# Image 0's statistics in one group average about a pivot, five loads, and a head-first start of the convolution

**Trace summary.** One profiled execution on the slowest core, in us unless ns is written; L12 is line 12 of the kernel. 1 busy time (PEld: TensorE's weight loads), 2 busy tenths in 40 slices (PEclk: granted clock), 3 DMA queues, 4 the chain that ended last, 5 costly groups with the idle time before them and its releaser, 6 DMA issues.

```text
span 102.8 us, 1977 instructions; the slowest of 8 cores (101.2 to 102.8 us)
## 1 busy us (share of the span) xinstructions
PE 86.5 (84%) x551; PEld 54.2 (53%) x551; DVE 85.6 (83%) x152; ACT 70.7 (69%) x91; POOL 17.2 (17%) x32
## 2 busy tenths in 40 slices
PE   0029796899799988699999999999999689999950
PEld 0029665755555644455565555655555345555840
DVE  3354963799999999999999999992899999997650
ACT  2355443697999789999999959964992953206530
POOL 5988590200000200000200000084000000000000
PEclk9999999999999999999999999999999999999997
DMA  1979999997003000002103002103430003770466
GB/s 18 271 212 302 336 317 312 360 324 278 10 3 156 0 0 0 6 0 89 70 0 156 6 0 90 66 0 159 157 156 3 0 6 156 312 312 0 163 251 217
DMA packets 3322, 13.56 MB, mean 132 GB/s; under 512 B 368, under 2 KB 880, under 8 KB 2928
## 3 DMA queue, kind: packets, MB, share of 16 engines
q1 hardware_dynamic: 3312, 13.44, 37.9%
HBM read 7.01 MB, written 6.42 MB: 131 GB/s over the span
## 4 chain that ended last, share of the span: by engine, by line
PE 46%; issue 14%; DVE 13%; ACT 10%; DMA 7%; POOLq 3%; DVEq 1%; SPq 1%; POOL 1%; ACTq 0%
PE ps L1031 30%; PE ps L1058 12%; DMA xt<-in_x 7%; POOLq L88 3%; ACT ps L474 3%; DVE frest L696 2%; PE ps L956 2%; ACT unused L425 1%; ACT fhead L468 1%; DVE xt L769 1%; PE ps L944 1%; PE ps L967 1%; ACT branch L489 1%; ACT xn L460 1%; DVE rest L299 1%
## 5 line engine op out<-in xcount | busy, mean ns | idle before, releaser
L1031 PE MATMUL ps<-head,wT 128*128 128x392 f16 (+2 forms) x153 | 47.8, 321 | 2.3 <-DVE rest L299 1.1
L1031 PE MATMUL ps<-rest,wT 128*128 128x392 f16 (+2 forms) x153 | 47.7, 321 | 0.0
L1058 PE MATMUL ps<-fhead,wF 128*128 128x392 f16 x72 | 23.8, 331 | 1.6 <-DVE frest L696 1.6
L1058 PE MATMUL ps<-frest,wF 128*128 128x392 f16 x72 | 23.8, 331 | 0.0
L1031 PEld LDWEIGHTS ps<-head,wT 128*128 128x128 f16 x153 | 15.0, 98 | 12.1 <-issue 2.8
L1031 PEld LDWEIGHTS ps<-rest,wT 128*128 128x128 f16 x153 | 14.9, 97 | 9.2
L474 ACT ACTIVATE ps<-ps,ybias,yscale 128x392 f32<-128x392 f32 (+2 forms) x17 | 10.7, 630 | 10.7 <-PE ps L1031 10.7
L696 DVE SCALAR_TENSOR_TENSOR frest<-form,scale,fhead 128x784 f16<-128x784 f32 x12 | 12.3, 1037 | 2.1 <-ACT fhead L468 2.1
L391 POOL TENSOR_TENSOR scale<-gvar,power 128x1 f32<-128x1 f32 x4 | 5.1, 1276 | 50.0 <-ACT gvar L431 47.3
L468 ACT ACTIVATE fhead<-form,scale 128x784 f16<-128x784 f32 x12 | 11.4, 957 | 2.1 <-DVE form L677 1.9
L949 PE MATMUL ps<-ident 128*128 128x128 f16 x58 | 6.2, 294 | 7.2 <-ACT ws L495 7.2
(11 more groups left out here) (95 smaller groups left out, 104.4 us busy)
## 6 DMA issues: line engine op xcount, KB each, us to landing
xt<-in_x SPq DMA_DIRECT2D x3, 1568.0 KB, 17.9
out<-xt SPq DMA_DIRECT2D x4, 784.0 KB, 3.5
out<-xt SPq DMA_DIRECT2D x7, 392.0 KB, 2.4
xt<-in_x SPq DMA_DIRECT2D x2, 392.0 KB, 8.1
xt<-in_x SPq DMA_DIRECT2D x1, 588.0 KB, 7.3
packed<-in_weights SPq DMA_DIRECT2D x1, 290.0 KB, 2.8
packed<-in_weights SPq DMA_DIRECT2D x1, 288.0 KB, 3.4
xt<-in_x SPq DMA_DIRECT2D x1, 196.0 KB, 9.0
```

The costliest lines, as they stand in the source:

```text
L1031: ins = pe.matmul(piece_psum(i, k), wT[:, tap, :], part[:, b, at + dy:at + dy + hi - lo, dx:dx + W], start=(tap == 0 and part is head), st ...
L1058: ins = pe.matmul(to, wF[:, dx, slot, :], part[:, i % RING, slot_rows(slot), dx:dx + W], start=(dx == 0 and part is fhead), stop=(dx == 2 ...
```

**Old kernel.**

| | us |
|---|---|
| time, median of 3 runs (lowest to highest) | 103.82 (103.55 to 104.31) |
| time of the profiled execution | 104.45 |
| its span, slowest of 8 cores (all cores) | 102.8 (101.2 to 102.8) |
| TensorE busy (share) | 86.5 (84%) |
| VectorE busy (share) | 85.6 (83%) |
| ScalarE busy (share) | 70.7 (69%) |
| GpSimd busy (share) | 17.2 (17%) |
| DMA moved | 13.56 MB |
| first convolution matmul starts | 20.79 |
| last convolution matmul ends, about | 99.1 |

**Computes.**

```python
# x: (32, 128, 56, 56) f32; w: (128, 128, 3, 3); per output channel gamma, beta, mean, var
def _gn(v, G=32, eps=1e-05):
    g = v.reshape(B_, G, C_ // G, H_, W_)
    m = jnp.mean(g, axis=(2, 3, 4), keepdims=True)
    s = jnp.var(g, axis=(2, 3, 4), keepdims=True)
    return ((g - m) / jnp.sqrt(s + eps)).reshape(v.shape)
...
fact = gamma * rsqrt(var + EPS)
ws = w * fact[:, None, None, None]
delta = max(abs(ws), axis=(1, 2, 3), keepdims=True) / QMAX
wq = quant(ws, delta)                  # round, clip to -128..127, times delta
y = conv_3x3_padded(_gn(x), wq) + bias_q[None, :, None, None]
x = x + where(y >= 0, y, 0.125 * y)
```

**Change tried.** Image 0 comes in five loads of 1, 2, 2, 2 and 1 eighths instead of four of 3, 2, 2 and 1. A group mean over the first three eighths is the pivot; the whole mean's distance from it and the square about it are averaged in one matmul of three columns. The first edge's head is written straight from the image, and its two pieces take all nine taps of the head ahead of those of the rest. Four of the six combined filters are made on TensorE (nine products of 512 columns instead of eighteen of 384), two by ScalarE from `wT`; these products stand behind the group average, one third of them behind the first piece. The lists of steps of TensorE, VectorE, ScalarE and the stores are put in another order throughout.

```diff
-    LOADS = (3, 2, 2, 1)
+    LOADS = (1, 2, 2, 2, 1)
+    PART = 3
...
-                act.activation(wF[:, dx, :, :].rearrange("p (g f) c -> p g (f c)", g=2), ps[:, at:at + 2, 0:3 * P],
+                act.activation(wF[:, dx, 0:MIXED, :].rearrange("p f c -> p (f c)"), ps[:, at, 0:MIXED * P],
                                ACT.Copy).then_inc(wF_ok, 1)
+            def end_filters():
+                act.wait_ge(wT_ok, 3)
+                for n, (dy, times) in enumerate(END_TAPS):
+                    act.activation(wF[:, :, MIXED + n, :], wT[:, 3 * dy:3 * dy + 3, :], ACT.Copy, scale=times).then_inc(wF_ok, 1)
...
+            def early_pivot():
+                dve.wait_ge(bn_ok, PART)
+                dve.bn_aggr(partial[:, :], stats[:, 0:PART, :].rearrange("p b s -> p (b s)")).then_inc(part_ok, 1)
+            def keep_pivot():
+                dve.wait_ge(pivot_done, 1)
+                dve.tensor_scalar(pivot[:, :], ps[:, 7, 3:4], -1.0, None, ALU.mult).then_inc(pivot_ok, 1)
             def first_image_spread():
-                gmean = ps[:, 7, 0:1]
+                dve.wait_ge(chan_ok, 1)
+                dve.wait_ge(pivot_ok, 1)
+                dve.tensor_scalar(spread[:, 0:1], chan[:, 0:1], pivot[:, :], 1.0 / LIFT, ALU.add, ALU.mult).then_inc(dev_ok, 1)
+                dve.tensor_scalar(spread[:, 2:3], chan[:, 0:1], pivot[:, :], -1.0 / LIFT, ALU.add, ALU.mult).then_inc(dev_ok, 1)
+                dve.tensor_scalar(within[:, :], chan[:, 1:2], LIFT ** -2, GN_EPS * LIFT ** -2, ALU.mult, ALU.add).then_inc(dev_ok, 1)
+                dve.wait_ge(dev_ok, 3)
+                dve.tensor_scalar(spread[:, 1:2], spread[:, 0:1], spread[:, 0:1], within[:, :], ALU.mult, ALU.add).then_inc(spread_ok, 1)
+            def first_image_scale():
+                away, square, back = ps[:, 7, 0:1], ps[:, 7, 1:2], ps[:, 7, 2:3]
                 dve.wait_ge(gmean_done, 1)
-                dve.tensor_tensor(dev[:, :], chan[:, 0:1], gmean, ALU.subtract).then_inc(dev_ok, 1)
...
-                dve.tensor_scalar(spread[:, :], dev[:, :], dev[:, :], chan[:, 1:2], ALU.mult, ALU.add).then_inc(spread_ok, 1)
-            def first_image_variance():
-                dve.wait_ge(gvar_done, 1)
...
+                dve.tensor_scalar(gvar[:, 0, :], away, back, square, ALU.mult, ALU.add).then_inc(gvar_ok, 1)
+                dve.tensor_scalar(centre[:, 0, :], away, -LIFT, pivot[:, :], ALU.mult, ALU.add).then_inc(centre_ok, 1)
...
             for n, (r0, r1) in enumerate(EARLY):
-                centred(r0, r1, piece).then_inc(early_xn, 1)
+                centred(r0, r1, edge_words(head, TOP)[:, r0:r1, :]).then_inc(early_head, 1)
+                centred(r0, r1, pixels).then_inc(early_xn, 1)
...
-                dve.tensor_copy(edge_words(head, TOP)[:, r0:r1, :], piece.rearrange("p (r w) -> p r w", w=W)).then_inc(early_head, 1)
...
             centre_bottom()
+            rest_bottom()
+            form_three(0)
             lower(0)
-            take_steps(dve, 1)
             form_one(0)
             add_direct(0, 0)
-            rest_bottom()
             form_two(0)
-            form_three(0)
+            take_steps(dve, 1)
             forms_ends(0)
             form_four(0)
+            form_rest(0, 0)
...
-            warm(44)
+            warm(36)
+            pe.wait_ge(average_ok, 3)
+            pe.wait_ge(part_ok, 1)
+            group_average(ps[:, 7, 3:4], partial[:, 0:1], pivot_done)
+            warm(12)
             pe.wait_ge(wq_ok, 2)
...
-            form_weights(0)
...
-            group_average(ps[:, 7, 0:1], chan[:, 0:1], gmean_done)
-            warm(4)
-            pe.wait_ge(centre_ok, 2)
+            warm(6)
+            pe.wait_ge(pivot_ok, 1)
+            pe.wait_ge(dev_ok, 3)
             pe.wait_ge(spread_ok, 1)
-            group_average(ps[:, 7, 1:2], spread[:, :], gvar_done)
-            pe.wait_ge(wT_ok, 3)
-            form_weights(1)
-            form_weights(2)
-            warm(10)
+            group_average(ps[:, 7, 0:3], spread[:, :], gmean_done)
...
                 if e == 0:
                     pe.wait_ge(early_head, k + 1)
-                    pe.wait_ge(early_rest, k + 1)
...
+                order = [(tap, part) for tap in range(TAPS) for part in (head, rest)]
+                if e == 0:
+                    order.sort(key=lambda entry: entry[1] is rest)
...
+            form_weights(0)
+            form_weights(1)
             direct(0, 0)
+            form_weights(2)
             direct(0, 1)
             mean(1)
             direct(0, 2)
-            direct(0, 3)
-            mean_square(1)
             forms(0, 0)
             mean(2)
             forms(0, 1)
+            direct(0, 3)
+            mean_square(1)
             forms(0, 2)
```

More of the change, by code:

```diff
@@ L34 @@
 TOP, BOTTOM = 0, 1
-FORM_TAPS = ((-4.0, -4.0, -4.0), (-4.0, 4.0, -4.0), (1.0, 2.0, 4.0), (1.0, -2.0, 4.0), (6.0, 0.0, 0.0), (0.0, 0.0, 24.0))
+MIXED = 4
+FORM_TAPS = ((-4.0, -4.0, -4.0), (-4.0, 4.0, -4.0), (1.0, 2.0, 4.0), (1.0, -2.0, 4.0))
+END_TAPS = ((0, 6.0), (2, 24.0))
 FORM_BANK = (0, 2, 1, 3, 4, 5)
@@ L117, in conv_block @@
         chan = sb("chan", [P, 2])
-        dev = sb("dev", [P, 1])
-        spread = sb("spread", [P, 1])
+        partial = sb("partial", [P, 2])
+        pivot = sb("pivot", [P, 1])
+        within = sb("within", [P, 1])
+        spread = sb("spread", [P, 3])
         centre = sb("centre", [P, B, 1])
@@ L138, in conv_block @@
         ident = sb("ident", [P, P], F16)
-        combine = sb("combine", [P, 3, FORMS, P], F16)
+        combine = sb("combine", [P, 3, MIXED, P], F16)
         eps = sb("eps", [P, 1])
@@ L186, in conv_block @@
         small_ok = sem("small_ok")
+        part_ok = sem("part_ok")
+        pivot_done = sem("pivot_done")
+        pivot_ok = sem("pivot_ok")
         gmean_done = sem("gmean_done")
@@ L294, in subtract_head @@
             e = edge_no(i, b)
+            if eng is nc.gpsimd:
+                eng.wait_ge(minus_ok, 2 * i)
             eng.wait_ge(xn_ok, e - 1)
@@ L306, in take_steps @@
             else:
-                for landed in x0_in[:3]:
+                for landed in x0_in[:4]:
                     eng.wait_ge(landed, 16)
@@ L351, in _ @@
             store_edge(2, BOTTOM)
-            store_set(2)
             store_set(1)
             store_edge(3, TOP)
+            store_set(2)
             store_set(3)
@@ L428, in variance @@
             def variance(i):
-                act.wait_ge(gvar_done, i + 1)
+                act.wait_ge(gvar_done, i)
                 act.activation(gvar[:, i, :], ps[:, SQUARE_BANK, 0:1], ACT.Identity, scale=LIFT ** -2,
@@ L533, in _ @@
             sums(2)
+            form_head(0, 0)
+            end_filters()
+            form_head(0, 1)
+            centres(1)
             affine(0, 1)
-            centres(1)
-            form_head(0, 0)
             squares(1)
-            affine(0, 2)
-            form_head(0, 1)
-            variance(1)
+            evict(0)
             form_head(0, 2)
             centres(2)
+            affine(0, 2)
+            variance(1)
+            affine(0, 3)
             group_shift(1)
+            edge_head(1, TOP)
+            normalise(1, TOP)
+            squares(2)
             form_head(1, 0)
-            edge_head(1, TOP)
-            evict(0)
-            normalise(1, TOP)
+            edge_head(1, BOTTOM)
+            normalise(1, BOTTOM)
+            affine(1, 0)
             sums(3)
-            affine(0, 3)
-            squares(2)
             form_head(1, 1)
-            normalise(1, BOTTOM)
             variance(2)
-            edge_head(1, BOTTOM)
-            form_head(1, 2)
-            affine(1, 0)
+            affine(1, 1)
             group_shift(2)
-            affine(1, 1)
             edge_head(2, TOP)
             normalise(2, TOP)
+            affine(1, 2)
+            form_head(1, 2)
+            evict(1)
             centres(3)
-            evict(1)
             squares(3)
-            affine(1, 2)
-            form_head(2, 1)
             form_head(2, 0)
             affine(1, 3)
+            form_head(2, 1)
+            normalise(2, BOTTOM)
             edge_head(2, BOTTOM)
-            normalise(2, BOTTOM)
+            bend(0)
+            affine(2, 0)
             form_head(2, 2)
-            affine(2, 0)
-            bend(0)
-            variance(3)
             bend(1)
-            group_shift(3)
-            form_head(3, 0)
-            edge_head(3, TOP)
             affine(2, 1)
             evict(2)
+            variance(3)
+            group_shift(3)
+            edge_head(3, TOP)
+            affine(2, 2)
+            form_head(3, 1)
+            form_head(3, 0)
+            affine(2, 3)
             normalise(3, TOP)
             form_head(3, 2)
-            affine(2, 2)
+            edge_head(3, BOTTOM)
             normalise(3, BOTTOM)
-            form_head(3, 1)
-            affine(2, 3)
-            edge_head(3, BOTTOM)
             bend(2)
@@ L620, in first_image_shift @@
```

(135 more changed lines are left out.)

29 lines of the change are left out of this document (10 added, 19 removed).

**Effect.** Run time went up by 2.1%.

The changed kernel takes 106.04 us, median of 6 runs, against 103.70 us for the kernel before, median of 6. The ratio to the kernel before is 1.0206, with a 95% interval of 1.0178 to 1.0234. The profiled execution took 105.85 us.

What follows compares the result with a forecast made beforehand. Image 0's statistics bound TensorE's start, then TensorE and VectorE are nearly full. TensorE gains about 2.4 us; VectorE's smaller gain, less 0.1 for added operations, was taken: minus 1.9, 103.8 to 101.9 us, range 100.3 to 103.5.

Steps and rivals of the forecast that it cites:

- The step "minus 2.0 us" for the pivot: Image 0's statistics: one average about a pivot leaves about 0.9 us of small VectorE operations instead of 2.9, minus 2.0 us.
- The head written directly: Ahead of the first matmul: the cast of 0.40 and the rest of 0.63 no longer stand there, minus about 1.1 us.
- as forecast (17.7): Start of TensorE's direct matmuls: the first product should move from 20.79 to about 17.7 us.
- The filter products moved behind the first piece: TensorE behind image 0's first piece: one third of the form weights now runs there, plus 0.7 us.
- The step that carries the gain to the end: Whole kernel: VectorE's gain, not TensorE's of about 2.4, sets the time; less 0.1 for added operations, minus 1.9 us.
- 1 to 2 us of waits for TensorE in image 0: Ahead of the first form rest: VectorE's new order makes TensorE wait one to two us, adding no VectorE work.
- 0.1 us for added operations: VectorE: small operations added by the change, 0.1 us taken off its gain.
- The way to the other side: Images 1 to 3: new orders make TensorE or VectorE wait 3 us or more, about 105.0; slower by over 1%: 0.09.

**Why the prediction missed.**

The prediction was a gain of 1.9 us, to 101.9, with a range up to 103.5. The kernel became 2% slower.

**The main cause.** TensorE's granted clock falls to half on some cores behind a wait that the change lengthened, and the new lists have no slack left to absorb it. Filler matmuls that only kept TensorE busy in its two idle stretches, with no step moved, took the ratio of the changed kernel to the kernel before from 1.0206 to 1.0068. Two further kernels on one chip, which differ in the fillers alone and both store image 2's middle set early, went from 1.0227 to 1.0074. That is 1.4 to 1.5 of the 2 per cent. The two fillers were not tried apart, but a longer one ahead of the average alone took out the first fall and made the kernel slower (1.035), which points to the one ahead of image 1's first piece. With the lists of steps of before behind the new start the kernel took 104.41 us against 104.08 for the kernel before, though seven of its eight cores lost clock as well: there a later wait of TensorE for VectorE shrank by 1.0 us on a core that fell. The changed kernel has no such wait: TensorE's last one ends at 42.03 us on core 5, where the kernel before still waited 1.3 us at 81 us. The rows of one fall, core 2 with the change, are these (TensorE's timeline):

```profile
42.42 0.48 PE L1067 MATMUL ps<-head,wT 128*128 128x392 f16 x1 [2.26 <-DVE rest L312]
...
43.03 0.53 PE L1067 MATMUL ps<-head,wT 128*128 128x392 f16 x1
43.35 0.53 PE L1067 MATMUL ps<-rest,wT 128*128 128x392 f16 x1
...
45.61 0.33 PE L1067 MATMUL ps<-head,wT 128*128 128x392 f16 x1
45.78 0.33 PE L1067 MATMUL ps<-rest,wT 128*128 128x392 f16 x1
```

Behind 2.26 us of idle time matmuls start 0.33 us apart, and from 45.6 us on 0.17 apart: 1.2 and then 2.4 GHz; the granted clock is 0.50 from 43 to 45 us and 1.00 from 46. The stretch from the first to the last direct matmul became 81.2 us on this core, against 79.8 on those at full clock. The Trainium skill's page "TensorE: Matmul & The Clock Gate", section "What's actually happening", has these two levels for an idle and a busy TensorE and says that the same kernel meets a different number of slow matmuls from run to run; the trace agrees, by the factor of two in the rows and by falls on some cores and not on others of one program. Its section "HAM oscillation — how this bites in real kernels" tells of a kernel in which each wait ahead of a group of matmuls makes the group start slow; by its figure the waits there were of 3 to 5 us. The fall behind the 2.26 us above is that pattern, behind a shorter wait.

**The clock was left out of the prediction, a term put at nothing without a reason.** In the profile before, the granted clock was 1.00 on every core through the work, so no row priced a fall. But the change takes filter products and filler out of the stretch ahead of the average and leaves 2.2 to 2.5 us idle there; that they go can be seen in the diff. That first fall was mostly harmless: on the core where it alone occurred, the waits behind it shrank and the stretch stayed at 79.77 us; on core 3, where it lasted longer, it cost the part of the core's 2.4 us that the second fall (1.4 to 1.6 us elsewhere) does not account for.

**The step "minus 2.0 us" for the pivot was right for one core only.** It was read from core 3, where the first of the two averages stood behind filter products that ran at half the rate of the other cores. These are the six products on core 3 and then on core 5, before the change:

```profile
13.67 2.12 PE L956 MATMUL ps<-combine,wq 128*128 128x384 f16 x6
```

```profile
12.62 1.14 PE L956 MATMUL ps<-combine,wq 128*128 128x384 f16 x6
```

The granted clock reads 1.00 on both, and why core 3 was slow there was not found. So the 1.1 us that it had over the others was no property of the two averages. From the start of the channel statistics to the group variance that core took 3.77 us; the other seven took 2.67 to 2.70. After the change all take 1.93 or 1.94. So seven cores won 0.74 us there. The head written directly was sized nearly right: from the variance to the first matmul 2.97 us became 2.05, a gain of 0.9 where 1.1 was forecast. The first piece began at 17.77 us on core 3, as forecast (17.7), and 3.02 us sooner; but the median of eight cores went from 19.40 to 17.84, only 1.56 sooner. The core that set the end before is not the one to size a start by, when the others stand just behind it.

**The filter products moved behind the first piece were sized right:** 0.7 us forecast, 0.65 measured.

**The step that carries the gain to the end (1.9 us, as VectorE's gain) failed.** The forecast allowed 1 to 2 us of waits for TensorE in image 0 and still took the gain to the end. It allowed 0.1 us for added operations; VectorE's busy time grew by 1.9 us (85.6 to 87.5 on core 5), though behind the start it was less full than before. On cores at full clock the stretch behind the first matmul grew by 1.69 us, which eats the 1.56. It does not take the new lists: with the old ones behind the new start it was 79.7 us too. What the rows point to is the wait ahead of image 1's first piece, and they show more than one chain that leads there. The steps in the changed kernel, on core 5, first before the change and then after (filters' evictions `wF`, the sums and squares of image 1 on ScalarE, their average on TensorE, the variance):

```profile
17.15 0.81 ACT L520 ACTIVATE wF<-ps 128x768 f16<-128x768 f32 x1 [2.48 <-PE ps L956]
17.86 2.81 ACT L410 ACTIVATE unused<-xt 128x3136 f32<-128x3136 f32 x1
...
30.80 0.23 ACT L425 ACTIVATION_READ_ACCUMULATOR unused<-xt,small 128x1 f32 x1
...
32.06 0.28 PE L944 MATMUL ps<-power,average 128*128 128x1 f32 x2
...
32.43 0.26 ACT L431 ACTIVATE gvar<-ps,eps 128x1 f32<-128x1 f32 x1
```

```profile
16.94 1.09 ACT L532 ACTIVATE wF<-ps 128x512 f16<-128x512 f32 x2 [3.57 <-DVE ybias L861]
18.69 1.09 ACT L459 ACTIVATE head<-xt,shift,scale 128x840 f16<-128x840 f32 x1 [0.67 <-DVE shift L655]
19.69 2.80 ACT L422 ACTIVATE unused<-xt 128x3136 f32<-128x3136 f32 x1
...
32.75 0.21 ACT L437 ACTIVATION_READ_ACCUMULATOR unused<-xt,small 128x1 f32 x1
...
36.57 0.28 PE L978 MATMUL ps<-power,average 128*128 128x1 f32 x2
...
36.94 0.26 ACT L443 ACTIVATE gvar<-ps,eps 128x1 f32<-128x1 f32 x1 [0.75 <-PE ps L978]
```

Before, two evictions stood in holes ahead of the sums. Now ScalarE idles 3.57 us, evicts, waits for the shift, writes an edge, and begins image 1's sums at 19.69 instead of 17.86, though TensorE began 1.58 us sooner. The two filters that it now makes itself took 0.92 us more of its time at 27.2 us. So its squares are summed at 32.96 instead of 31.03. The larger part is TensorE's own list: their average, which stood ahead of the form products, now stands behind two groups of them, and runs at 36.57, 3.6 us after the squares are there (1.0 before). Image 1's variance comes 4.5 us later, 1.9 by ScalarE and 2.6 by the list; later steps make up for part of it, and its first piece starts at 42.03 instead of 40.26.

With the lists of before behind the new start the average is back in its place (32.05 us on core 7), but the wait stays 2.2 us. There the rows show this, on core 7 (the variance, GpSimd's scale, the shift):

```profile
33.44 0.28 ACT L443 ACTIVATE gvar<-ps,eps 128x1 f32<-128x1 f32 x1
...
33.87 2.05 POOL L403 TENSOR_TENSOR scale<-gvar,power 128x1 f32<-128x1 f32 x1 [16.97 <-ACT gvar L443]
...
36.06 0.29 ACT L449 ACTIVATE shift<-centre,scale 128x1 f32<-128x1 f32 x1 [1.18 <-POOL scale L403]
```

The variance stands behind ScalarE's two filters and comes 1.1 us later than before the change (32.30), GpSimd's scale takes 2.05 us instead of 0.55, and the shift is 1.4 us late (34.66 before). So the gain was eaten in two different ways by the two sets of lists. This was only read from the traces; no run undid one of these steps alone, and why GpSimd's operation took longer stays open. The waits (+1.4) and the products (+0.65) sum to 0.3 us more than the 1.69 measured; this was not taken apart.

**The way to the other side** was named: waits of 3 us or more from the new orders, giving 105.0. The lists were the culprit, but through lost slack and clock; the waits themselves grew by 1.4 us. That the number named there lies near the 106.04 measured is in part luck.

**In short, the steps that failed:** the start was sized from one core (3.0 us sooner there, 1.56 in the median), the 1 to 2 us of waits that the prediction itself foresaw were left out of its sum (the stretch grew by 1.69 us and ate the rest), and the clock was put at nothing (1.4 to 1.5 per cent).

**What stays open.** The tail behind the last matmul is 4.2 to 4.7 us after the change, against 3.9 to 4.2 before. It was 4.2 to 6.0 us with the two fillers, 5.4 to 6.3 with the long filler ahead of the average alone, and 4.8 to 5.1 with image 2's middle set stored early. Why it varies so was not found. The 6.0 us belong to an execution that took 105.87 us. With the lists of before behind the new start the tail was 3.7 to 4.2 us (3.8 to 4.7 with the long filler as well), so the longer tail came with the new lists; by the profiles it is what is left of their cost once the fillers are in. The 0.7% that remain then are the start, the stretch and this tail together (-1.56, +1.69, and +0.4 us or more, by the profiles).

**What to carry to other kernels.**

When a start is moved forward, list what every other engine must have done by the second stage, ScalarE and GpSimd too; a gain of TensorE alone lasts until its first wait for the others. Keep TensorE's idle stretches short or filled with cheap matmuls that end before the awaited operand comes, and measure the filler against the gap of the earliest core: one that was too long delayed the start of a core by more than a microsecond. A schedule in which TensorE waits for nothing late in the kernel has lost what hid its clock; slack that looks like waste can be what keeps eight cores together. Size a gain from several cores, not from the slowest alone.

**What was not expected of the hardware.**

A wait of 2.15 to 2.27 us was enough for the granted clock to fall behind it, on 18 of 40 cores of the same or nearly the same program, and not on the other 22 (one of which waited 1.83 us); a wait of 1.1 us at the same place was followed by none on 8 cores. A fall in image 1 cost 1.4 to 1.6 us of the stretch where TensorE had no slack, and at most 0.2 us on eight of nine cores where it had (1.1 us on the ninth). In all ten runs of the kernel with the old lists 70 of 80 cores had a mean clock under 0.985, and its time was still that of the kernel before.

At the first pieces, 11 of the 22 cores that idled 1.7 us or more ahead of the average fell, over the seven changed kernels. Of the 34 that idled less, one did, and there the clock was down from 13 us on, behind an earlier idle stretch of 1.71 us. On cores with no fall in image 1, a fall at the first pieces cost at most 0.2 us of the stretch where the clock was 0.76 or more over 15 to 25 us, and 0.7 us on the one core where it was 0.66.

Two rows show a slow engine that the clock row does not: in the profile before, core 3's six filter products took 2.12 us where core 5's took 1.14, at a granted clock of 1.00 on both. And GpSimd's scale, one value per partition, took 0.55 us for image 1 and 3.4 for image 3 on all eight cores before the change, and 2.05 for image 1 on all eight with the lists of before behind the new start.
